# Router columns in the scores' product, values in products and banks of their own, ranks in the softmax's bank

## The chip, the cores and the metric

The kernel runs on one NeuronCore of a Trainium2 chip. The metric is device time in microseconds. The core has five engines with programs of their own, tied together by semaphores: TensorE (PE in the rows; PEld is its weight load), VectorE (DVE), ScalarE (ACT), GpSimd (POOL) and SyncE (SP), which here issues most of the DMA transfers. Products land in PSUM, eight banks of 512 fp32 columns each.

## The reference

x has 128 graphs of 64 nodes with 256 features, 8192 tokens in all. Two layers are computed, each a graph part and an expert part with a layer norm ahead and a residual around it. The change lies in the first graph part and in the router's logits of the first expert part:

```python
# first graph part, X = layernorm(x)
qk = X @ Wqk; q, k = jnp.split(qk, 2, axis=-1)
v = X @ Wv
agg = jnp.einsum('bij,bjd->bid', adj, k * mask[:, :, None])
w = inv_scale * mask * jnp.einsum('bid,bid->bi', q, agg)
x = x + jax.nn.softmax(w, axis=1)[:, :, None] * v
# first expert part, xt = layernorm(x) as rows
scores = jax.nn.softmax(xt @ wg + bg, axis=-1)      # 8 experts
# two experts a token, each: gelu(xt @ w1[e]) * (xt @ w3[e]) @ w2[e]
```

The second layer is three graph convolutions and an expert chosen per graph.

## The kernel before

The tokens are cut into 64 tiles of 128 (two graphs a tile), in 16 groups of four. There are three stages: A is the first graph part with the routing of the first expert part, then come 135 items of 128 rows, each through one expert, then stage C, the second layer.

**Stage A.** The scores need q.(adj k); the kernel folds both weight matrices into one, so that a tile needs z = X (Wq Wk^T), then u = adj z, then the row sums of u times X. The logits are linear in X and in v, so per tile two sets of 8 router columns of X are taken (X wg and X Wv wg, the centred wg), and VectorE puts the logits together once the norms are known. The weights zvw of a feature row hold, side by side, 256 columns for z, 256 for v and 16 router columns.

The order of work on every engine is written out by hand, in loops over groups g. On TensorE each half group i (two tiles) issues: z_and_v(2i), xn_transposes(i + 1), gate_and_adj(2i - 1), in odd halves p_to_columns(g - 1), z_and_v(2i + 1), in even halves w_to_rows(g - 1), and gate_and_adj(2i). Here

- z_and_v(t) (line 1023) multiplies the transposed tile (two blocks of 128 features, k = 0 and 1) by 512 columns into one of three banks, 2 + t % 3. An fp32 matmul stands as two records (passes) in the profile.
- gate_and_adj(t) multiplies the same transposed tile by the 16 router columns (line 1032) into bank 5 or 6 behind column 256, and then the adjacency by z (line 1037) into columns 0 to 255 of the same bank.
- w_to_rows(g) (line 1043) turns the group's scores into rows in bank 7; VectorE subtracts the maximum (sub_max), ScalarE takes the exponential (exp_w, line 836), VectorE divides (prob), and p_to_columns (line 1048) turns the probabilities back into columns, also in bank 7.
- route_ranks(part) (line 1058) counts, for a chunk of 12, 16 or 20 tiles, how many tokens each expert has got, from the mask both that VectorE makes in weigh(1). It stands in the group two after ROUTE_AT (groups 6, 10 and 15), behind gate_and_adj of the group's first tile, and writes bank 1. VectorE reads the ranks in counts and places.

ScalarE's copy_zv(t) copies z (times the mask, line 811) and v (line 814) out of the bank; between these copies stand copy_xnT (line 805, the transposed tiles), norm_x (the normalisation of the next group, line 818), exp_w and norm_x1. VectorE's dot_w(t) (line 1319) takes the row sums of the scores, and for every second tile copies the router columns of two tiles to SBUF (line 1322). Its norm statistics (lines 1300 and 1304) go to GpSimd, whose rsqrt (lines 613 to 619) makes the scale and shift that ScalarE's norm_x and norm_x1 wait for. In the same queue GpSimd splits expert weights (line 673), and from group 7 on it issues the indirect DMAs (line 642) that scatter the tokens of a routed chunk to their experts, three or four tiles a group.

TensorE waits in z_and_v(t) until v of tile t - 3 is copied, in gate_and_adj(t) for w_dot of tile t - 2 and for the copy of the router columns of that bank.

## Time and profile before

| what | value |
|---|---|
| median of three runs | 1399.48 us (1394.93 to 1406.48) |
| profiled execution, its own time | 1396.51 us |
| its span | 1394.8 us |
| TensorE busy (matmuls) | 1242.7 us, 89% |
| VectorE / ScalarE / GpSimd busy | 57% / 38% / 41% |
| stage A | about 15 to 238 us of the span |

The share of busy time is a mean over stages. In rows of the timeline the first number is the start in us from the span's start, the second how long the row (x4 is four merged instructions) took; what stands in brackets is the idle time of the engine just ahead of the row and what ended it. Matmuls overlap, so how long one takes is read from the start of one row to the start of the next.

### The profile page before, as it was taken

How to read it: one execution, taken by the hardware profiler on the slowest of the kernel's cores; microseconds unless marked ns; L12 is line 12 of the kernel's file. 1: busy time of each engine (PE TensorE's matmuls, PEld its weight loads, DVE VectorE, ACT ScalarE, POOL GpSimd, SP SyncE). 2: the span in 40 equal slices, each digit the busy share in tenths (PEclk: the TensorE clock that was granted, in tenths of full speed). 3: DMA queues.
4: the chain of work that ended last, by engine and by line, in shares of the span. 5: the costliest groups of instructions: out<-in, count | busy, mean ns of one | idle time of the engine just before them, and what ended most of it. 6: DMA issues, size and time to landing. Idle time of an engine off the chain costs nothing.

```text
span 1394.8 us, 28447 instructions
## 1 busy us (share of the span) xinstructions
PE 1242.7 (89%) x7190; PEld 1010.5 (72%) x7191; DVE 795.4 (57%) x2186; ACT 530.5 (38%) x1084; POOL 566.4 (41%) x712
## 2 busy tenths in 40 slices
PE   7989997896999966999999999995899989898974
PEld 5555553785788855888888888884777777777762
DVE  2688878577634422444444444443577777777762
ACT  4656564441223311222333223331455444454530
POOL 3545776554454476033023202004445454454300
PEclk9999999899999987999999999998999999999996
DMA  9557665554565547344234333113257676676745
GB/s 310 165 165 231 205 193 174 178 157 146 161 192 160 190 162 214 98 146 143 83 116 143 102 98 98 55 54 98 82 162 204 201 215 184 207 212 192 193 116 172
DMA packets 172356, 222.33 MB, mean 159 GB/s; under 512 B 34176, under 2 KB 131200, under 8 KB 172288
## 3 DMA queue, kind: packets, MB, share of 16 engines
q1 hardware_dynamic: 133632, 129.29, 31.4%
q0 software_dynamic: 38656, 92.30, 21.7%
q8 instruction: 23, 0.38, 0.1%
q14 instruction: 45, 0.37, 0.1%
HBM read 159.00 MB, written 62.52 MB: 159 GB/s over the span
## 4 chain that ended last, share of the span: by engine, by line
PE 47%; DVE 7%; issue 3%; DMA 1%; POOL 1%; ACT 1%; SPq 1%; DVEq 0%; POOLq 0%
PE bank L1113 26%; PE bank L1203 8%; PE bank L1189 5%; PE bank L1241 4%; PE bank L1137 3%; DVE work L1750 2%; DVE w_lo L1825 1%; PE bank L1105 1%; PE bank L1215 1%; POOL work L754 1%; DVE st L1765 1%; DVE work L1757 1%; DVE w_lo L1831 1%; ACT xg L944 1%; DMA work<-xs_dram 0%
## 5 line engine op out<-in xcount | busy, mean ns | idle before, releaser
L881 ACT ACTIVATE hsT_hi<-bank 128x512 fp32r<-128x512 f32 x135 | 80.7, 598 | 375.4 <-PE bank L1137 372.4
L1674 DVE TENSOR_TENSOR work<-bank,work 128x512 f32<-128x512 f32 x135 | 93.4, 692 | 179.0 <-PE bank L1113 89.1
L1113 PE MATMUL bank<-w_hi,xsT_hi 128*128 x540 | 182.7, 420 | 0.0
L1203 PE MATMUL bank<-gw_sb,work 128*128 128x256 f32 x768 | 181.3, 386 | 0.0
L1113 PE MATMUL bank<-w_lo,xsT_hi 128*128 x540 | 171.0, 398 | 0.0
L1113 PE MATMUL bank<-w_hi,xsT_lo 128*128 x540 | 168.5, 393 | 0.0
L666 POOL DMA_DIRECT2D w_hi<-in_w x48 | 35.6, 758 | 298.2 <-PE bank L1113 296.3
L1203 PEld LDWEIGHTS bank<-gw_sb,work 128*128 128x128 f32 x768 | 141.7, 191 | 17.8 <-ACT work L939 0.2
L754 POOL DMA_INDIRECT work<-ys_dram,slot_now x128 | 124.2, 970 | 49.4 <-issue 36.0
L642 POOL DMA_INDIRECT xs_dram<-xg,slot_now x128 | 126.3, 987 | 38.2 <-issue 33.1
L1667 DVE TENSOR_TENSOR hsT_lo<-bank,hsT_hi 128x512 fp32r<-128x512 f32 x135 | 93.4, 692 | 76.6 <-ACT hsT_hi L881 75.7
L1023 PE MATMUL bank<-work 128*128 128x512 f32 x256 | 127.1, 620 | 0.4 <-issue 0.4
L673 POOL TENSOR_TENSOR w_lo<-work,w_hi 128x1024 fp32r<-128x1024 f32 x48 | 113.5, 2383 | 34.2 <-issue 32.2
L1113 PEld LDWEIGHTS bank<-w_lo,xsT_hi 128*128 128x128 f32 x540 | 103.1, 191 | 23.9
L1113 PEld LDWEIGHTS bank<-w_hi,xsT_lo 128*128 128x128 f32 x540 | 102.5, 190 | 24.4
L876 ACT ACTIVATE work<-bank 128x512 f32<-128x512 f32 x135 | 80.7, 598 | 95.5 <-PE bank L1113 95.5
L613 POOL TENSOR_TENSOR ve<-mv,cst 128x4 f32<-128x4 f32 x64 | 13.5, 211 | 244.7 <-DVE mv L1772 151.1
L1680 DVE COPY work<-bank 128x256 f32<-128x256 f32 x135 | 57.3, 425 | 97.3 <-PE bank L1113 97.3
L1750 DVE TENSOR_TENSOR work<-bank,gb_sb 128x512 f32<-128x512 f32 x96 | 65.0, 688 | 73.0 <-PE bank L1203 72.5
L1113 PEld LDWEIGHTS bank<-w_hi,hsT_hi 128*128 128x128 f32 x540 | 83.0, 190 | 26.4 <-issue 16.3
L1113 PEld LDWEIGHTS bank<-w_hi,xsT_hi 128*128 128x128 f32 x540 | 93.3, 193 | 11.4
L1113 PE MATMUL bank<-w_hi,hsT_hi 128*128 x540 | 87.7, 285 | 13.3 <-DVE hsT_lo L1667 13.3
(187 smaller groups left out, 2239.9 us busy)
## 6 DMA issues: line engine op xcount, KB each, us to landing
work<-in_we SPq DMA_DIRECT2D x128, 256.0 KB, 3.0
work<-in_w POOLq DMA_DIRECT2D x48, 512.0 KB, 4.4
w_hi<-in_w POOLq DMA_DIRECT2D x48, 512.0 KB, 5.6
work<-xs_dram SPq DMA_DIRECT2D x135, 128.0 KB
ys_dram<-work SPq DMA_DIRECT2D x135, 128.0 KB
work<-in_x SPq DMA_DIRECT2D x16, 512.0 KB, 5.5
x_dram<-work SPq DMA_DIRECT2D x16, 512.0 KB, 3.0
n_dram<-work SPq DMA_DIRECT2D x16, 512.0 KB, 3.4
```

What stands on the lines that cost most here:

```text
L642: pool.indirect_dma_start(xs_dram, IndirectOffsetOnAxis(ap=at, axis=0), xg[:, q % 2, j], None).then_inc(scattered[q % 2], 16)
L673: pool.tensor_tensor(in_ring(w_lo, w, slot), w_raw[w], in_ring(w_hi, w, slot).bitcast(F32), ALU.subtract).then_inc(lo_done, 1)
L754: pool.indirect_dma_start(yg[:, g.slot, j, c], None, ys_dram, IndirectOffsetOnAxis(ap=at, axis=0)).then_inc(yg_in[g.slot], 16)
L876: act.activation(g_sb[:, i.slot], bank[2 + i.slot][:, :], ACT.Gelu).then_inc(gelu_done, 1)
L881: act.activation(hsT_hi[:, i.slot], bank[0][:, :], ACT.Copy).then_inc(hsT_hi_ready, 1)
L1023: mm = pe.matmul(bank[2 + t % 3][:, :], xnT[:, t % GT, k], zvw[:, k, 0:2 * D], start=(k == 0), stop=(k == KD - 1))
L1113: mm = pe.matmul(to, a[:, k * P:(k + 1) * P], w[:, ds(w_columns + k * n, n)], start=(a is hi and w is w_hi and k == 0), stop=(a is lo and ...
L1189: mm = pe.matmul(bank[pair][:, (j * KD + k) * P:(j * KD + k + 1) * P], src[:, 2 * pair + j, k * P:(k + 1) * P], adj_sb[:, g.slot, 2 * pair ...
L1203: mm = pe.matmul(bank[2 + pair][:, j * D:(j + 1) * D], hT[:, 2 * pair + j, k], gw_sb[:, layer, k], start=(k == 0), stop=(k == KD - 1))
L1667: dve.tensor_tensor(hsT_lo[:, i.slot], bank[0][:, :], hsT_hi[:, i.slot].bitcast(F32), ALU.subtract).then_inc(hsT_ready, 1)
L1674: dve.tensor_tensor(h_sb[:, i.slot], bank[4 + i.slot][:, :], g_sb[:, i.slot], ALU.mult).then_inc(h_done, 1)
L1750: dve.tensor_tensor(part, bank[2 + pair].rearrange("p (j n) -> p j n", j=2), gb_sb[:, layer].unsqueeze(1).to_broadcast([P, 2, D]), ALU.add ...
```

## The change

- zvw's columns change places: 256 for z, then the 16 router columns, then 256 for v (V0 = 272 is where v begins).
- z_and_v(t) makes two products: z with the router columns, 272 columns, into bank 2 or 3, and v, 256 columns, into bank 4 or 1. Each waits for the copies of tile t - 2 out of its own bank.
- gate_and_adj becomes times_adj_a: the 16-column product is gone.
- ScalarE's copy_zv copies z, then the 16 router columns (new), then v. VectorE's copy of the router columns is gone; logits waits for ScalarE's instead.
- route_ranks of the first three chunks writes bank 7 from column 160 on, and stands half a group later, behind times_adj_a of the group's second tile and ahead of p_to_columns. It waits for VectorE to be done with the score rows of that bank (w_sub_done), and w_to_rows of the same group waits until the ranks are read.

```diff
@@ -54,6 +54,7 @@
 ITEMS = 2 * TILES + MOST_PAD
 PART_ITEMS = (FI, ITEMS - FI)
 ROWS = (E0 * REGION_T + MOST_PAD) * P
+V0 = D + 2 * E0
 WEIGHTS = 2 * KD * F0 + KF * D
 LOADS = 2 * E0
 EPS = 1e-5
...
@@ -284,7 +285,8 @@
         bank56 = ctx.enter_context(nc.psum_tensor("bank56", [P, 2, 512], F32))
         bank += [bank56[:, 0], bank56[:, 1]]
         bank.append(ctx.enter_context(nc.psum_tensor("bank7", [P, 512], F32)))
-        route_bank = (bank[1], bank[1], bank[1], bank[7])
+        z_bank, v_bank = (bank[2], bank[3]), (bank[4], bank[1])
+        RANKS = 160
 
 
         consts_in = sem("consts_in")
...
@@ -807,11 +810,13 @@
 
             def copy_zv(t):
 
-                act.wait_ge(zv_mm, t + 1)
-                act.activation(z_sb[:, t % GT], bank[2 + t % 3][:, 0:D], ACT.Copy, scale=mask[:, t:t + 1]
+                act.wait_ge(zg_mm, t + 1)
+                act.activation(z_sb[:, t % GT], z_bank[t % 2][:, 0:D], ACT.Copy, scale=mask[:, t:t + 1]
                                ).then_inc(z_ready, 1)
+                act.activation(xv_wg[:, t], z_bank[t % 2][:, D:V0], ACT.Copy).then_inc(xv_ready, 1)
+                act.wait_ge(v_mm, t + 1)
                 wait(act, x1_done, t // GT - 1)
-                act.activation(v_sb[:, t // GT % 2, t % GT], bank[2 + t % 3][:, D:2 * D], ACT.Copy
+                act.activation(v_sb[:, t // GT % 2, t % GT], v_bank[t % 2][:, 0:D], ACT.Copy
                                ).then_inc(v_ready, 1)
 
             def norm_tile(dst, src, rstd, shift, t):
...
@@ -1018,19 +1023,20 @@
 
             def z_and_v(t):
                 pe.wait_ge(xnT_ready, t // 2 + 1)
-                wait(pe, v_ready, t - 2)
+                wait(pe, xv_ready, t - 1)
                 for k in range(KD):
-                    mm = pe.matmul(bank[2 + t % 3][:, :], xnT[:, t % GT, k], zvw[:, k, 0:2 * D],
+                    mm = pe.matmul(z_bank[t % 2][:, 0:V0], xnT[:, t % GT, k], zvw[:, k, 0:V0],
                                    start=(k == 0), stop=(k == KD - 1))
-                mm.then_inc(zv_mm, 1)
-
-            def gate_and_adj(t):
+                mm.then_inc(zg_mm, 1)
+                wait(pe, v_ready, t - 1)
+                for k in range(KD):
+                    mm = pe.matmul(v_bank[t % 2][:, 0:D], xnT[:, t % GT, k], zvw[:, k, V0:V0 + D],
+                                   start=(k == 0), stop=(k == KD - 1))
+                mm.then_inc(v_mm, 1)
+
+            def times_adj_a(t):
 
                 wait(pe, w_dot, t - 1)
-                wait(pe, xv_read, t // 2)
-                for k in range(KD):
-                    pe.matmul(bank56[:, t % 2, D:D + 2 * E0], xnT[:, t % GT, k], zvw[:, k, 2 * D:2 * D + 2 * E0],
-                              start=(k == 0), stop=(k == KD - 1))
                 g = t // GT
                 pe.wait_ge(z_ready, t + 1)
                 pe.wait_ge(adj_in[g % 2], 32 * (g // 2 + 1))
...
@@ -1040,6 +1046,9 @@
             def w_to_rows(g):
                 pe.wait_ge(w_dot, GT * (g + 1))
                 wait(pe, p_col_done, g)
+                for part in range(CHUNKS - 1):
+                    if g == ROUTE_AT[part] + 2:
+                        pe.wait_ge(rank_read, part + 1)
                 pe.matmul(bank[7][0:GT, 0:P], w_col[:, GT * g:GT * (g + 1)], ident, start=True, stop=True
                           ).then_inc(w_row, 1)
 
...
@@ -1053,9 +1062,14 @@
                 pe.wait_ge(both_ready, part + 1)
                 wait(pe, rank_read, part)
                 n = CHUNK_T[part] * E0
+                if part < CHUNKS - 1:
+                    pe.wait_ge(w_sub_done, ROUTE_AT[part] + 2)
+                    to = bank[7][:, RANKS:]
+                else:
+                    to = bank[7]
                 a = both[:, 0:CHUNK_T[part], :].rearrange("p t e -> p (t e)")
                 for c, triangle in enumerate(("ones", "before")):
-                    mm = pe.matmul(route_bank[part][:, c * n:(c + 1) * n], const_of(triangle), a, start=True, stop=True)
+                    mm = pe.matmul(to[:, c * n:(c + 1) * n], const_of(triangle), a, start=True, stop=True)
                 mm.then_inc(ranks_mm, 1)
 
             xn_transposes(0)
...
@@ -1079,17 +1093,17 @@
                 if i + 1 < 2 * GROUPS:
                     xn_transposes(i + 1)
                 if i >= 1:
-                    gate_and_adj(2 * i - 1)
+                    times_adj_a(2 * i - 1)
+                if i % 2 and g - 2 in ROUTE_AT:
+                    pe.wait_ge(consts_in, 16 * CONSTS)
+                    route_ranks(ROUTE_AT.index(g - 2))
                 if i % 2 and g >= 1:
                     p_to_columns(g - 1)
                 z_and_v(2 * i + 1)
                 if i % 2 == 0 and g >= 1:
                     w_to_rows(g - 1)
-                gate_and_adj(2 * i)
-                if i % 2 == 0 and g - 2 in ROUTE_AT:
-                    pe.wait_ge(consts_in, 16 * CONSTS)
-                    route_ranks(ROUTE_AT.index(g - 2))
-            gate_and_adj(2 * i + 1)
+                times_adj_a(2 * i)
+            times_adj_a(2 * i + 1)
             w_to_rows(GROUPS - 1)
             p_to_columns(GROUPS - 1)
             pe.wait_ge(tabled, 1)
...
@@ -1318,8 +1332,6 @@
                 u = bank56[:, t % 2, 0:D]
                 dve.tensor_tensor_reduce(u, u, xn[:, t // GT % 2, t % GT], mask_s[:, t:t + 1], 0.0, ALU.mult, ALU.add,
                                          w_col[:, t:t + 1]).then_inc(w_dot, 1)
-                if t % 2:
-                    dve.tensor_copy(xv_wg[:, t - 1:t + 1, :], bank56[:, :, D:D + 2 * E0]).then_inc(xv_read, 1)
 
             def sub_max(g):
                 rows = bank[7][0:GT, 0:P].rearrange("j (g n) -> j g n", g=2)
...
@@ -1371,7 +1383,7 @@
                     self.t0, self.T = CHUNK_T0[part], CHUNK_T[part]
                     self.at = slice(0, self.T)
                     self.all = slice(self.t0, self.t0 + self.T)
-                    self.bank = route_bank[part]
+                    self.bank = bank[7][:, RANKS:] if part < CHUNKS - 1 else bank[7]
                     self.a, self.b, self.c, self.p, self.both = (
                         v[:, self.at, :] for v in (r_a, r_b, r_c, r_p, both))
                     self.pick = [pick[:, c, self.at, :] for c in range(2)]
...
@@ -1386,6 +1398,7 @@
                 def logits(self):
 
                     dve.wait_ge(rstd2_done, (self.t0 + self.T) // GT)
+                    dve.wait_ge(xv_ready, self.t0 + self.T)
                     dve.wait_ge(consts_in, 16 * CONSTS)
                     step(dve.tensor_tensor(self.k, ve1[:, self.all], rstd1[:, self.all], ALU.mult))
                     step(dve.tensor_tensor(self.k, self.k, rstd2[:, self.all], ALU.mult))
```

The places in which zvw's columns are filled follow the new layout, and the semaphores are renamed to match.

On TensorE, in group 6, around the first chunk's ranks, before (bank and work are PSUM and the big SBUF tile):

```order
L1023 MATMUL bank<-work 128x512 x2
L1043 MATMUL bank<-cst,w_col 4x128
L1032 MATMUL bank<-work 128x16 x2
L1037 MATMUL bank<-work 128x256
L1058 MATMUL bank<-work,cst 128x96 x2
L1023 MATMUL bank<-work 128x512 x2
L1015 MATMUL bank<-cst,work 128x128 x4
L1032 MATMUL bank<-work 128x16 x2
L1037 MATMUL bank<-work 128x256
L1048 MATMUL bank<-cst,w_prob 128x4
L1023 MATMUL bank<-work 128x512 x2
```

The same place now:

```order
L1033 MATMUL bank<-work 128x256 x2
L1052 MATMUL bank<-cst,w_col 4x128
L1043 MATMUL bank<-work 128x256
L1028 MATMUL bank<-work 128x272 x2
L1033 MATMUL bank<-work 128x256 x2
L1020 MATMUL bank<-cst,work 128x128 x4
L1043 MATMUL bank<-work 128x256
L1072 MATMUL bank<-work,cst 128x96 x2
L1057 MATMUL bank<-cst,w_prob 128x4
L1028 MATMUL bank<-work 128x272 x2
L1033 MATMUL bank<-work 128x256 x2
```

The 512-column product is split in 272 and 256 columns, the 128x16 rows are gone, and the rank product (128x96) has moved from behind the group's first adjacency product to behind its second.

On ScalarE, the copies of group 1's first tiles, before:

```order
L805 ACTIVATE work<-bank 128x512
L818 ACTIVATE work<-work,shift,rstd 128x256 x2
L811 ACTIVATE work<-bank,mask 128x256
L814 ACTIVATE work<-bank 128x256
L836 ACTIVATE w_exp<-w_sub 4x128
L811 ACTIVATE work<-bank,mask 128x256
```

And now:

```order
L808 ACTIVATE work<-bank 128x512
L823 ACTIVATE work<-work,shift,rstd 128x256 x2
L814 ACTIVATE work<-bank,mask 128x256
L816 ACTIVATE work<-bank 128x16
L819 ACTIVATE work<-bank 128x256
L841 ACTIVATE w_exp<-w_sub 4x128
L814 ACTIVATE work<-bank,mask 128x256
L816 ACTIVATE work<-bank 128x16
```

Between the copy of z (with the mask) and that of v stands a 128x16 copy for every tile.

## Rows read from the trace of the kernel before

**Rows 1.** Windows: stretch, length, busy of PE, PEld, DVE, ACT, POOL, clock, DMA, GB/s.
```profile
32.70:82.00 49.30, 49.30 (x211) 29.45 (x210) 35.96 (x153) 31.22 (x73) 24.36 (x39) 1.00 0.66 198
82.00:99.50 17.50, 15.48 (x54) 9.04 (x52) 14.68 (x54) 9.40 (x24) 7.16 (x13) 0.80 0.38 113
114.50:139.00 24.50, 24.50 (x105) 14.69 (x104) 20.16 (x87) 16.07 (x38) 15.57 (x25) 1.00 0.60 182
169.50:238.00 68.50, 59.34 (x249) 34.48 (x248) 54.44 (x218) 37.27 (x90) 49.86 (x71) 1.00 0.59 186
15.00:238.00 223.00, 206.12 (x836) 121.26 (x836) 166.12 (x678) 127.93 (x299) 135.80 (x201) 0.98 0.66 205
```

**Rows 2.** Timeline, PE: first and last of five w_to_rows.
```profile
32.68 0.38 PE L1043 MATMUL bank<-cst,w_col 128*4 128x128 f32 x2
...
81.78 0.38 PE L1043 MATMUL bank<-cst,w_col 128*4 128x128 f32 x2
```

**Rows 3.** Timelines of POOL, ACT and PE: waits of stage A's second half.
```profile
168.50 0.19 POOL L613 TENSOR_TENSOR ve<-mv,cst 128x4 f32<-128x4 f32 x1 [1.18 <-DVE mv L1304]
...
175.52 0.20 POOL L613 TENSOR_TENSOR ve<-mv,cst 128x4 f32<-128x4 f32 x1 [5.15 <-DVE mv L1304]
...
199.58 1.09 ACT L818 ACTIVATE work<-work,shift,rstd 128x256 f32<-128x256 f32 x2 [4.79 <-POOL shift L619]
...
200.72 0.66 PE L1015 MATMUL bank<-cst,work 128*128 128x128 f32 x4 [1.81 <-ACT work L818]
...
241.23 0.20 POOL L613 TENSOR_TENSOR ve<-mv,cst 128x4 f32<-128x4 f32 x1 [5.16 <-DVE mv L1304]
```

**Rows 4.** Chain that ended last: its first step.
```profile
524.16 2.39 DMA xs_dram<-xg,slot_now
```

**Rows 5.** Timeline, PE: start, us, operation, count; one steady tile and its neighbour.
```profile
39.23 0.51 PE L1032 MATMUL bank<-work 128*128 128x16 f32 x4
39.59 0.68 PE L1037 MATMUL bank<-work 128*128 128x256 f32 x2
40.11 1.88 PE L1023 MATMUL bank<-work 128*128 128x512 f32 x4
41.83 0.60 PE L1015 MATMUL bank<-cst,work 128*128 128x128 f32 x4
```

**Rows 6.** Chain that ended last: start, us, what; stage C's weight product.
```profile
982.45 3.47 PE bank L1203 x16
```

**Rows 7.** Groups by form, 15 to 238: busy us, mean ns, idle before.
```profile
L814 ACT ACTIVATE work<-bank 128x256 f32<-128x256 f32 x64 | 23.9, 373 | 0.0
...
L1322 DVE COPY work<-bank 128x32 f32<-128x32 f32 x31 | 5.8, 187 | 0.0
```

**Rows 8.** Timelines of PE and DVE, first routing chunk: [idle before <-releaser].
```profile
99.72 0.28 DVE L1327 TENSOR_REDUCE w_max<-bank 4x2 f32<-4x128 f32 x1 [1.43 <-PE bank L1043]
...
103.03 0.66 PE L1058 MATMUL bank<-work,cst 128*128 128x96 f32 x4 [2.28 <-DVEq L1444]
...
106.79 0.49 DVE L1319 CUSTOM_DVE_ANT_0 bank<-bank,work,mask_s 128x256 f32<-128x256 f32 x1 [0.85 <-PE bank L1037]
```

**Rows 9.** Timelines of PE and DVE, second and third routing chunk.
```profile
156.52 1.19 PE L1058 MATMUL bank<-work,cst 128*128 128x128 f32 x4 [1.20 <-issue]
...
161.82 0.49 DVE L1319 CUSTOM_DVE_ANT_0 bank<-bank,work,mask_s 128x256 f32<-128x256 f32 x1 [2.35 <-PE bank L1037]
...
232.63 0.49 DVE L1319 CUSTOM_DVE_ANT_0 bank<-bank,work,mask_s 128x256 f32<-128x256 f32 x1 [2.20 <-PE bank L1037]
```

**Rows 10.** Timelines of POOL, DVE and PE, group 5.
```profile
82.97 2.36 POOL L673 TENSOR_TENSOR w_lo<-work,w_hi 128x1024 fp32r<-128x1024 f32 x1
...
83.24 2.20 DVE L1409 TENSOR_TENSOR work<-work,r_k 128x96 f32<-128x96 f32 x1
...
85.77 0.26 DVE L1421 TENSOR_TENSOR work<-work,top 128x96 f32<-128x96 f32 x1
...
88.29 0.58 PE L1048 MATMUL bank<-cst,w_prob 4*128 4x4 f32 x2 [2.02 <-DVE w_prob L1338]
```

More of the change, by code:

```diff
@@ L325, in program @@
         xnT_ready = sem("xnT_ready")
-        zv_mm = sem("zv_mm")
+        zg_mm = sem("zg_mm")
+        v_mm = sem("v_mm")
         z_ready = sem("z_ready")
@@ L330, in program @@
         w_dot = sem("w_dot")
-        xv_read = sem("xv_read")
+        xv_ready = sem("xv_ready")
         w_row = sem("w_row")
@@ L459, in _ @@
             load_x(1)
-            load(zvw[:, :, D:2 * D], by_k(wv), zv_w_in)
+            load(zvw[:, :, V0:V0 + D], by_k(wv), zv_w_in)
             load(wvT_stage, by_k(wvT), zv_w_in)
@@ L1070, in _ @@
                     mm = pe.matmul(bank[1][:, (1 + b) * E0:(2 + b) * E0], wvT_stage[:, k, b * P:(b + 1) * P],
-                                   zvw[:, k, 2 * D:2 * D + E0], start=(k == 0), stop=(k == KD - 1))
+                                   zvw[:, k, D:D + E0], start=(k == 0), stop=(k == KD - 1))
             mm.then_inc(wvg_mm, 1)
@@ L1586, in _ @@
             for k in range(KD):
[L1587 removed]
+                ins = dve.scalar_tensor_tensor(out=zvw[:, k, D:D + E0], in0=bank[1][:, 0:E0], scalar=-1.0 / D,
                                                in1=wg0_sb[:, k], op0=ALU.mult, op1=ALU.add)
@@ L1591, in _ @@
             for b in range(KD):
-                ins = dve.tensor_copy(zvw[:, b, 2 * D + E0:2 * D + 2 * E0], bank[1][:, (1 + b) * E0:(2 + b) * E0])
+                ins = dve.tensor_copy(zvw[:, b, D + E0:V0], bank[1][:, (1 + b) * E0:(2 + b) * E0])
             ins.then_inc(wvg_ready, 1)
```

1 line of the change is left out of this document (removed).

## The prediction

> **What bounds the kernel now.** I first read the busy times by stretch. The change touches only stage A, about 15 to 238 us. There TensorE is busy for 206 of 223 us at a granted clock of 0.98 [rows 1]. The mean hides different limits. In the stretch from 32.7 to 82 and in that from 114.5 to 139, TensorE never idles [rows 1]. The row transposes w_to_rows, one per group, start at 32.68 and at 81.78, four groups apart: 12.27 us for a group of four tiles [rows 2]. Around the routing steps VectorE sets the pace: from 82.0 to 99.5 it is busy 14.7 of 17.5 us, and the clock is down to 0.80 [rows 1]. From about 177 us on GpSimd sets it: its wait of 5.15 us at 175.52 is its last one in stage A before 235 us, and the normalisations that it feeds reach ScalarE 4.79 us late at 199.58, which stops TensorE for 1.81 us at 200.72 [rows 3].
>
> What stage A saves reaches the end only if the expert stage follows it rigidly. The chain that ended last starts at a scatter that lands from 524.16 on [rows 4]. These scatters stand in GpSimd's program behind weight loads that wait for TensorE's own expert items, and those start after stage A, so I take the later stages as moving with it, unchanged.
>
> **The change, part by part.**
>
> *TensorE, one tile.* Now z and v take four 512-column passes (two matmuls, two passes each), 40.11 to 41.83 = 1.72 us; the router's 16 columns four short ones, 39.23 to 39.59 = 0.36; the adjacency product two 256-column ones, 39.59 to 40.11 = 0.52 [rows 5]. Together 2.60 us. Of the router's passes nearly all is the load of the 128x128 weights, which so short a stream can't cover. Afterwards the same weights serve 272 columns, and v has four passes of 256. The nearest row for such passes back to back is stage C's weight product: 16 in 3.47 us, 0.217 each [rows 6]. So 4 x 0.217 x 272/256 = 0.92 and 4 x 0.217 = 0.87. The adjacency product costs 0.52 as now, or 0.43 (two at 0.217) if its weight load hides behind a full-length pass instead of following a 16-column one. New tile: 2.22 to 2.31; saved 0.29 to 0.38. I take 0.35, near the upper end, because in every group both adjacency products of a pair follow passes of 128 or more columns. The other bound is that passes of this length don't hide their weights: at the adjacency product's own 0.26 a pass, eight cost 2.08, just what 1.72 + 0.36 cost now, and nothing is saved.
>
> *VectorE.* The 128x32 copy of router columns goes, 0.187 us every second tile [rows 7]: 0.37 a group, which counts only where VectorE sets the pace.
>
> *ScalarE.* One 128x16 copy per tile comes in. No row shows its size. Above: the 128x256 copy, 0.373, sixteen times as wide. Below: nothing but the issue of an instruction, say 0.1. VectorE's copy of 32 columns, 0.187, is the nearest in width [rows 7]. I take 0.2, so 13 us over 64 tiles on an engine busy for 128 of 223 us [rows 1]. Elsewhere the wait for the products covers it (dearest case 0.373, 24 us, still under the 95 us in which it idles); where GpSimd made ScalarE late [rows 3] it adds 0.2 in front of the exponential, and I charge 0.5 in all. The Trainium skill (ScalarE: Activation LUTs, What ACT_TABLE_LOAD costs) gives an activation without pointer operands 186 ns plus 0.833 ns per column, an estimate of 0.20 us here: by it a copy so narrow is nearly all fixed cost, which speaks against moving it to an engine of its own instruction; the sum would be the same.
>
> *Waits for the banks.* z and v of tile t now wait for the copies of tile t-2 instead of t-3, since each has two banks. Behind a waiting product stand the transposes and the adjacency product, for which VectorE waits. In a steady group the copies of a tile end before the next tile's product ends, so a tile of slack remains: nothing.
>
> *The rank products.* Now TensorE waits 2.28 us for the router's both-mask at 103.03 with the next tile's product queued behind it, and VectorE then waits 0.85 for its adjacency product at 106.79 [rows 8]. In the next routing chunk TensorE waits 1.20 and VectorE 2.35; in the third VectorE waits 2.20 [rows 9]. The change moves the ranks behind one more tile's products, about 3 us later. The mask is ready by then, and these waits go. What is late next is p_to_columns behind them, by two short products. The added wait for rank_read lies ahead of a transpose that waits for later VectorE work anyhow: nothing.
>
> **The sum.** Up to 81.78: 20 tiles at 0.35 = 7.0. Groups 5 and 6, VectorE's: two groups of copies 0.74, the 0.85, and 0.6 of the 1.43 that VectorE waits at 99.72 [rows 8], which a shorter TensorE stream shortens; half of group 7, 0.7. That makes 9.9 by about 120 us, where GpSimd begins to scatter. From there to 177 the VectorE and TensorE side could gain 0.7 + 1.4 (groups 7, 8) + 0.37 + 2.72 (groups 9, 10) + 0.9 = 6.1; GpSimd can follow by its own waits, 1.18 + 5.15 = 6.3 [rows 3]. So 16.0. From 177 to 215 GpSimd is pinned: nothing. Groups 14 and 15: 0.37 + 2.20. Total 18.6, less 0.5 for ScalarE, less 1.0 because TensorE idles longer in VectorE's groups and loses more clock there: 17.
>
> The profiled execution has a span of 1394.8 and took 1396.51; the sum gives a span of 1377.8 and 1379.5. The median of the three runs stands 3 us above the profiled one; I forecast 1381.
>
> **The rivals.**
>
> *GpSimd keeps its time.* Each scatter unit costs the same whatever TensorE does. If the scatters are pinned from 122 us rather than from 177 (the waits of 1.18 and 5.15 [rows 3] close without moving what follows), only the 9.9 of the start and about 1 at the end pass: -11, 1387. For it: from 175.52 to 241.23 GpSimd waits for nobody [rows 3]. Against: both waits are for VectorE, whose work moves.
>
> *The passes don't get cheaper* (0.26 each, above). Then only waits and copies count, 0.74 + 0.85 + 0.6 + 0.37 + 2.72 + 2.57 less ScalarE's 0.5: -7, 1391. Against it: stage C's 0.217.
>
> *Slower: TensorE falls to half clock in VectorE's and GpSimd's groups.* It did for part of the stretch from 82.0 to 99.5, clock 0.80 [rows 1], with a wait of 2.02 us in it [rows 10]; with less work it idles more. A group needs some 10.9 us at 2.4 GHz and 21.8 at 1.2. From 81.78 to 238 eleven groups take 156 us, 14.2 each, so a group wholly at half clock costs 7.6. From three such groups on the kernel is slower than before; four give 1381 + 30 = 1411. Against: from 169.5 to 238 TensorE idles 9 of 68.5 us and the clock stays at 1.00 [rows 1].
>
> *More than forecast.* VectorE's product at 83.24 takes 2.20 us beside GpSimd's split of 2.36 at 82.97; the same shape at 85.77 takes 0.26 [rows 10]. This one makes the probabilities late, and TensorE's 2.02 wait and the clock loss (0.20 of 17.5 = 3.5 us) follow. If another timing takes the two apart, 1.9 + 3.5 more, -22 to -23: 1375. Against: the split waits for a statistic that VectorE finishes at the same place of its own program. By the Trainium skill (SBUF — State Buffer, Who interferes with whom) such a pair takes turns at a shared port for a whole instruction; by that rule, the trace agrees, and this rival stands or falls with the order in which both start.
>
> **How the numbers follow.** Forecast 0.52 (its own range 1377 to 1385); GpSimd pinned 0.17; passes no cheaper 0.13; more than forecast 0.12; slower 0.06. The range from 1372 to 1394 takes in all but the slow case and tails. Faster by over 1% (under 1385.5, about what a measurement of this kernel can tell from no change): most of the forecast and the larger gain, 0.62; within 1%: 0.33; slower: 0.05.
>
> **What would show it.** Four passes of 272 columns in 0.92 us and of 256 in 0.87, the adjacency product in under 0.5; a group of 10.9 us where it was 12.27; no wait of TensorE ahead of the ranks; VectorE's waits of 0.85, 2.35 and 2.20 gone; GpSimd's first wait-free stretch starting some 10 us earlier and its last stage-A scatter some 16. Passes at 0.26, new waits of TensorE for ScalarE's copies, or long stretches at half clock would make it wrong; so would expert items that don't start 17 us earlier.

## The result and the profile after

The changed kernel takes 1396.18 us (median of 12 runs, 1384.81 to 1403.29) against 1401.47 us for the kernel before (12 runs beside them): a ratio of 0.9946, interval 0.9921 to 0.9970. Two later sets gave 1393.07 against 1400.32 (0.9940, 0.9914 to 0.9965) and 1392.36 against 1399.94 (0.9925, 0.9891 to 0.9958). So the change is worth 5 to 8 us, where 18.5 were forecast (1381 against the 1399.5 then known); it stays within 1%. The profiled execution took 1397.78 us, span 1395.3, mean granted clock 0.948 (before: 0.962).

Windows of the changed kernel (stretch, length, busy of PE, PEld, DVE, ACT, POOL, clock, DMA, GB/s); [rows 1] are the same view of before:

```profile
15.00:238.00 223.00, 187.28 (x845) 147.20 (x844) 175.19 (x681) 135.47 (x369) 138.86 (x209) 0.92 0.68 212
28.30:77.20 48.90, 44.85 (x210) 35.19 (x210) 37.41 (x145) 31.96 (x89) 24.89 (x40) 0.97 0.80 240
77.20:93.40 16.20, 12.55 (x53) 9.76 (x54) 14.61 (x52) 8.88 (x25) 6.02 (x10) 0.89 0.36 106
177.00:227.00 50.00, 41.48 (x168) 31.97 (x167) 37.24 (x143) 26.63 (x74) 37.93 (x55) 0.87 0.55 178
```

Where TensorE never idled it now does: four groups take 48.9 us, hardly less than the 49.1 of [rows 2], with 4 us idle. The mean clock between 15 and 238 us fell from 0.98 to 0.92; taken only up to the last w_to_rows, at 227.2 us, it is 0.94.

A steady tile on TensorE, in the timeline:

```profile
33.23 1.03 PE L1033 MATMUL bank<-work 128*128 128x256 f32 x4
34.09 0.59 PE L1043 MATMUL bank<-work 128*128 128x256 f32 x2
34.52 1.08 PE L1028 MATMUL bank<-work 128*128 128x272 f32 x4
35.44 1.03 PE L1033 MATMUL bank<-work 128*128 128x256 f32 x4
36.30 0.60 PE L1020 MATMUL bank<-cst,work 128*128 128x128 f32 x4
```

From start to start z takes 0.92, v 0.86, the adjacency product 0.43: 2.21 us against 2.60 [rows 5]. The saving of 0.39 a tile, 25 us over 64, is all there. What TensorE waited for between 15 and 238 us (the waits by cause: total, times, longest), before:

```profile
PE bank L1043 <- DVE w_col L1319: 4.3, 3, 1.8
PE bank L1048 <- DVE w_prob L1338: 3.6, 3, 2.0
```

and after:

```profile
PE bank L1052 <- DVE w_col L1333: 15.5, 10, 2.7
PE bank L1057 <- DVE w_prob L1350: 11.5, 9, 3.1
```

TensorE's own time has turned into waits for VectorE's scores (w_col) ahead of w_to_rows, and for its probabilities.

### The profile page after: what moved, and what is told of

The parts are those of the page before. It is cut to its first block, busy times and chain, and to the rows that moved or that the text cites. A ratio compares the mean times of both kernels' runs of the same rounds, so it can differ in the third digit from the quotient of the medians.

```text
span 1395.3 us, 28476 instructions
## 1 busy us (share of the span) xinstructions
PE 1229.4 (88%) x7190; PEld 1043.8 (75%) x7191; DVE 798.3 (57%) x2154; ACT 535.0 (38%) x1148; POOL 566.0 (41%) x712
## 4 chain that ended last, share of the span: by engine, by line
PE 46%; DVE 8%; issue 3%; POOL 2%; DMA 1%; SPq 1%; ACT 1%; DVEq 0%; POOLq 0%
PE bank L1127 26%; PE bank L1217 7%; PE bank L1203 5%; PE bank L1255 3%; PE bank L1151 3%; DVE work L1763 2%; POOL work L757 2%; DVE w_lo L1838 1%; PE bank L1119 1%; PE bank L1229 1%; DVE work L1770 1%; DVE st L1778 1%; DVE w_lo L1844 1%; ACT xg L949 1%; DVE mv L1785 0%
## 5 line engine op out<-in xcount | busy, mean ns | idle before, releaser
L1203 PE MATMUL bank<-work,xg 128*128 128x128 f32 x512 | 70.3, 293 | 31.9 <-ACT xg L949 31.8
```

Source lines behind the costliest of these rows:

```text
L1203: mm = pe.matmul(bank[pair][:, (j * KD + k) * P:(j * KD + k + 1) * P], src[:, 2 * pair + j, k * P:(k + 1) * P], adj_sb[:, g.slot, 2 * pair ...
```

## The experiments

Four lengths, read from each kernel's one profile, carry the comparison. A: from the first to the last (16th) start of w_to_rows; A and W are differences of starts rounded to 0.1 us. W: between two of GpSimd's weight loads in the expert stage (290.29 and 330.67 us before, 280.49 and 326.28 after). Wait: TensorE's idle time ahead of stage C's first product. C: from that product to the end. The same stage A took 193.7 to 198.9 us in four profiles after the change and 205.5 to 210.7 in three before it, so a difference of 2 or 3 us in one profile's A shows nothing by itself. Times are medians; ratio and 95% interval are to the kernel before in the same set.

| kernel | us | ratio, interval | A | W | wait | C |
|---|---|---|---|---|---|---|
| before | 1401.5 | | 205.5 | 40.4 | 17.04 | 416.1 |
| before_again | 1400.3 | 0.9999, 0.9970 to 1.0028 | 208.9 | 40.8 | 16.81 | 415.7 |
| changed | 1396.2 | 0.9946, 0.9921 to 0.9970 | 198.9 | 45.8 | 15.06 | 425.8 |
| after_again | 1393.1 | 0.9940, 0.9914 to 0.9965 | 194.6 | 45.9 | 15.07 | 428.1 |
| after_third | 1392.4 | 0.9925, 0.9891 to 0.9958 | 193.7 | 45.7 | 15.09 | 427.3 |
| move_only | 1391.2 | 0.9924, 0.9891 to 0.9957 | 201.5 | 41.4 | 16.99 | 424.2 |
| move_only_again | 1393.0 | 0.9939, 0.9910 to 0.9967 | 201.3 | 41.8 | 17.32 | 419.5 |
| ranks_back | 1403.2 | 1.0005, 0.9975 to 1.0036 | 200.7 | 46.0 | 15.07 | 426.0 |
| pe_extra | 1401.1 | 0.9992, 0.9963 to 1.0021 | 199.4 | 45.9 | 15.13 | 426.2 |
| ve_extra | 1401.2 | 0.9986, 0.9958 to 1.0013 | 200.8 | 46.0 | 15.08 | 432.6 |
| ve_extra_before | 1411.0 | 1.0073, 1.0040 to 1.0106 | 215.5 | 40.7 | 16.32 | 421.0 |
| x_early | 1388.0 | 0.9904, 0.9871 to 0.9937 | 192.4 | 45.7 | 15.05 | 425.3 |
| thin_splits | 1388.4 | 0.9909, 0.9879 to 0.9939 | 187.4 | 45.9 | 15.08 | 425.4 |
| split4 | 1383.4 | 0.9865, 0.9833 to 0.9897 | 191.9 | 40.0 | 15.08 | 426.0 |
| split4_before | 1394.1 | 0.9938, 0.9909 to 0.9966 | 207.8 | 39.4 | 16.15 | 420.3 |
| best | 1382.7 | 0.9854, 0.9814 to 0.9894 | 189.9 | 40.7 | 15.12 | 425.5 |
| best_old_products | 1388.4 | 0.9889, 0.9843 to 0.9935 | 198.3 | 41.3 | 16.47 | 415.5 |
| hold_after | 1390.9 | 0.9918, 0.9888 to 0.9948 | 195.8 | 45.6 | 16.93 | 420.4 |
| hold_before | 1404.4 | 1.0027, 0.9993 to 1.0060 | 210.7 | 41.7 | 18.59 | 429.2 |
| best_hold | 1380.5 | 0.9855, 0.9817 to 0.9893 | 190.1 | 41.2 | 17.00 | 419.7 |

### The change taken apart: pe_extra, move_only, ranks_back

pe_extra gives TensorE its 16-column passes back, in the changed kernel:

```diff
             def times_adj_a(t):
                 wait(pe, w_dot, t - 1)
+                for k in range(KD):
+                    pe.matmul(bank56[:, t % 2, D:V0], xnT[:, t % GT, k], zvw[:, k, D:V0],
+                              start=(k == 0), stop=(k == KD - 1))
```

> The changed kernel with four extra 16-column passes per tile ahead of the adjacency product (the same passes as before the change, results unused): TensorE's tile grows by about 0.36 us, 23 us over 64 tiles, and the rest of the change stays. Theory A (after the change VectorE sets the pace in most groups, and TensorE waits 24 us for its w_col and w_prob in stage A): TensorE's slack takes up about half of it; the last w_to_rows starts at 236 to 240 instead of 227.2, and the time is about 1402 to 1406, 0.5% over the changed kernel, near the kernel before. Rival B (TensorE is still the bound): the last w_to_rows at about 250, the time 15 us or more over the changed kernel. Rival C (the saving on TensorE never counted, the gain came from waits and copies alone): under 3 us over the changed kernel, still faster than before.

A came out at 199.4 us, against 193.7 to 198.9 for three profiles of the changed kernel (195.8 more in hold_after, whose stage A is the same; mean of the four 195.8). Its steady tile, in the timeline:

```profile
37.04 1.03 PE L1033 MATMUL bank<-work 128*128 128x256 f32 x4
37.91 0.52 PE L1041 MATMUL bank<-work 128*128 128x16 f32 x4
38.27 0.68 PE L1046 MATMUL bank<-work 128*128 128x256 f32 x2
38.78 1.08 PE L1028 MATMUL bank<-work 128*128 128x272 f32 x4
39.70 1.03 PE L1033 MATMUL bank<-work 128*128 128x256 f32 x4
```

The adjacency product, again behind 16-column passes, is back at 0.51 us, so a tile takes 2.66 (37.04 to 39.70): 0.45 more than in the changed kernel and even 0.06 more than before the change. That is some 29 us of TensorE work, not the 23 that were expected. It cost 3.6 us of stage A (its end lay at 230.6 us, not at the 236 to 240 that theory A expected), and 5 to 9 us of time. Rivals B and C fall; the saving on TensorE counts even less than theory A had it. The clock took part in this: from 15 us to the last w_to_rows the mean granted clock was 0.99 in pe_extra and 0.94 to 0.96 in the four profiles of the changed stage A, and TensorE's busy time rose by 18.6 us only (202.4 against 183.8 on the mean). So the 3.6 us are the price of the extra work less what the higher clock gave back; no run takes the two apart.

move_only is the kernel before with route_ranks standing where the change puts it, and nothing else:

```diff
                     gate_and_adj(2 * i - 1)
+                if i % 2 and g - 2 in ROUTE_AT:
+                    pe.wait_ge(consts_in, 16 * CONSTS)
+                    route_ranks(ROUTE_AT.index(g - 2))
...
                 gate_and_adj(2 * i)
-                if i % 2 == 0 and g - 2 in ROUTE_AT:
-                    pe.wait_ge(consts_in, 16 * CONSTS)
-                    route_ranks(ROUTE_AT.index(g - 2))
```

> The kernel before with the rank products alone moved half a group later (bank 1 stays theirs, products and copies as before). Theory A: the waits of 2.28, 1.20, 0.85, 2.35 and 2.20 us around the ranks go, and stage A ends 2 to 5 us earlier than 238.2; time 0 to 4 us under the kernel before. Rival D (the move itself harms, because p_to_columns and the chunk's counts come later): stage A no shorter, time equal or above the kernel before.

It did more than expected: 1391.2 us, as fast as the whole change. Its A is 7.0 us shorter than the mean of before, before_again and hold_before (208.4). In a second set:

> The move of the rank products alone, again. Its 1391.2 us lay under the whole change although its stage A ended 9 us later than the changed kernel's. Theory H (what the new products gain in stage A is given back in stage C by TensorE's clock): 1389 to 1394 again, within 3 us of the changed kernel, with stage C at 424 us or less in the profile. Rival (the 1391 was a lucky set of runs): 1396 or more, between the kernel before and the changed one.

1393.0 us: the move alone equals the whole change. ranks_back is the other half: the changed kernel with the ranks half a group earlier, still in bank 7.

> The changed kernel with the rank products put back behind the adjacency product of the group's third tile, half a group earlier, still in bank 7. Theory A: TensorE waits for the mask again ahead of the ranks (2 to 3 us in each of three chunks) and VectorE behind it; stage A ends 3 to 6 us later than in the changed kernel, and the time is 3 to 6 us above it, near the kernel before. Rival: VectorE sets the pace anyhow and the wait costs under 2 us.

It took 1403.2 us, no gain at all over the kernel before and 7 to 11 us above the changed kernel, more than expected. The waits ahead of the ranks are back. Timeline of ranks_back, PE:

```profile
98.11 0.66 PE L1072 MATMUL bank<-work,cst 128*128 128x96 f32 x4 [3.08 <-DVEq L1457]
...
151.04 1.20 PE L1072 MATMUL bank<-work,cst 128*128 128x128 f32 x4 [1.62 <-DVEq L1457]
...
224.15 0.78 PE L1072 MATMUL bank<-work,cst 128*128 128x160 f32 x4 [1.78 <-DVEq L1457]
```

and of the changed kernel:

```profile
97.45 0.66 PE L1072 MATMUL bank<-work,cst 128*128 128x96 f32 x4 [0.46 <-issue]
...
150.45 0.61 PE L1072 MATMUL bank<-work,cst 128*128 128x128 f32 x4
...
221.09 0.71 PE L1072 MATMUL bank<-work,cst 128*128 128x160 f32 x4
```

What VectorE waits for the adjacency product between 95 and 238 us (total, times, longest) follows the ranks' place, whatever the products. Before the change, in the changed kernel, in move_only and in ranks_back:

```profile
DVE bank L1319 <- PE bank L1037: 7.3, 7, 2.3
DVE bank L1333 <- PE bank L1043: 2.8, 4, 1.4
DVE bank L1319 <- PE bank L1037: 3.3, 6, 0.8
DVE bank L1333 <- PE bank L1043: 7.2, 3, 3.3
```

So of the 12.6 us by which A shrank (208.4 to 195.8), 7.0 are the ranks' place and 5.6 the products and copies, if one starts from move_only (201.4); from ranks_back (200.7) it is 4.9 and 7.7. Either is right within the spread of the profiles: each half is worth 5 to 8 us of stage A. In the time they differ. The move alone gains 7 to 9 us, the products alone (ranks_back) nothing: all kernels that have them, and whole splits on GpSimd, lose 5 us again in column W, and in C they are longer too. The next sections are on these two losses.

### How much VectorE sets the pace: ve_extra, ve_extra_before

Both put one more VectorE instruction ahead of each dot product, in the changed kernel and in the one before:

```diff
+                dve.tensor_reduce(extra[:, t:t + 1], xn[:, t // GT % 2, t % GT, 0:128], AX.X, ALU.add)
                 dve.tensor_tensor_reduce(u, u, xn[:, t // GT % 2, t % GT], mask_s[:, t:t + 1], 0.0, ALU.mult, ALU.add,
```

> The changed kernel with one extra VectorE instruction per tile in stage A (a 128x128 reduction into an unused column, estimated 0.2 us), put ahead of the tile's dot product. 64 of them are 13 us. Theory A (VectorE sets the pace in most groups after the change): 8 to 12 us more, both at the last w_to_rows (235 to 240) and in the time. Rival B (TensorE is the bound): under 4 us more.

> The kernel before with the same extra VectorE instruction per tile (13 us in all). Theory A: there TensorE's stream set the pace in about half of the groups, so 3 to 7 us more than the kernel before, clearly less than the same instruction costs the changed kernel. Rival B: under 4 us in both kernels. Rival E (VectorE set the pace already before the change): 8 us or more here too.

The instruction took 272 ns, 17.4 us in all. It cost the changed kernel 5.0 us of A and 5 to 9 us of time, and the kernel before 7.1 us of A and 10 us of time. Theory A expected it to cost the changed kernel clearly more; it doesn't. VectorE's work counted before the change as well (rival E), and after it counts for no more. Neither 29 us on TensorE nor 17 on VectorE come through in full in the changed kernel. My reading, which no run shows by itself, is that its stage A hangs on the turn of hands from tile to tile (product, dot product, rows, softmax, columns), in which each engine waits for the other in turn, and not on one engine's total. "VectorE is the bound", as theory A had it, is too simple.

### Two waits that the saving ran into: x_early, thin_splits, split4, split4_before

VectorE's longest wait in the early groups of the changed kernel, in its timeline:

```profile
36.44 1.40 DVE L1314 BATCH_NORM_STATS2 st<-work 128x6 f32<-128x256 f32 x4 [5.91 <-DMA work<-in_x]
```

It waits for the fourth group of x, which stands in SyncE's queue behind the constants and the zero fills. x_early issues it ahead of them:

```diff
             load_adj_a(1)
+            load_x(3)
             for dst, src in (
...
-                if g + 3 < GROUPS:
+                if 1 <= g and g + 3 < GROUPS:
                     load_x(g + 3)
```

> The changed kernel with the load of the fourth group of x put ahead of the constants and zero fills in the queue. Theory A: VectorE's wait of 5.91 us at 36.44 us for that load goes, the second to the third w_to_rows take about 11 us instead of 14.75 between their starts, so stage A ends 2 to 3 us earlier, and the time falls by as much or less. Rival: the load is late by the traffic and not by its place; the wait stays at 3 us or more and nothing changes.

The wait is gone, w_to_rows starts at 28.3, 39.0, 49.8 and 60.5 us, and the time is 1388.0 us, 4 to 8 less than the changed kernel's, more than the 2 to 3 expected.

The other wait is GpSimd's splits of expert weights. thin_splits leaves nearly all of the six in stage A out, and with them what the low parts of two experts' weights add to the result:

```diff
-                    split((g - 1) // 3, (g - 1) // 3, (g - 1) % 3)
+                    split((g - 1) // 3, (g - 1) // 3, (g - 1) % 3, 16)
```

> The changed kernel with the six splits of stage A (w_lo of the first two experts) cut from 1024 columns to 16 and w_lo cleared once by VectorE ahead of stage A; what those experts' low parts add is left out. It prices what the stage A splits cost VectorE. Theory F: stage A ends 5 to 9 us earlier than 227.2 (of 14 us of splits VectorE meets about half), the rest as in the changed kernel. Rival: under 2 us earlier, the splits lie beside slack.

The 16 stands for columns 0 to 15 alone. A fell to 187.4 us, 8.4 under the mean, and the time to 1388.4. split4 leaves nothing out and cuts each split into four instructions:

```diff
-                pool.tensor_tensor(in_ring(w_lo, w, slot), w_raw[w], in_ring(w_hi, w, slot).bitcast(F32),
-                                   ALU.subtract).then_inc(lo_done, 1)
+                for c in range(0, KD * F0, KD * F0 // 4):
+                    part = slice(c, c + KD * F0 // 4)
+                    ins = pool.tensor_tensor(in_ring(w_lo, w, slot)[:, part], w_raw[w][:, part],
+                                             in_ring(w_hi, w, slot)[:, part].bitcast(F32), ALU.subtract)
+                ins.then_inc(lo_done, 1)
```

> The changed kernel with each of GpSimd's 128x1024 weight splits cut into four of 128x256, in stage A and in the expert stage. Theory F (a VectorE instruction that starts beside a split waits for the whole of it, 1.8 to 2.4 us, and VectorE sets the pace): the longest such VectorE instruction falls to about 0.9 us, stage A ends 2 to 5 us earlier, the 5.4 us lost between the weight loads of 280 and 326 us shrink to 1 to 3, and the time falls by 4 to 8 us against the changed kernel. Rival G (what VectorE loses beside a split is its share of a port, whatever the piece): the sum of the stretches stays, and the time with it, within 2 us.

> The kernel before with GpSimd's splits in four pieces and nothing else. The split of 7.09 us at 295.57 there meets one VectorE instruction only (1.86 us at 296.24) and stage A is TensorE's in more groups, so the gain is smaller than the 9.6 us it brought the changed kernel: 2 to 6 us, 1395 to 1398. Rival (the pieces help GpSimd's and VectorE's later work whatever the order): 8 us or more here too, and then the splits don't explain what the change lacked.

split4 takes 1383.4 us, 9 to 13 less than the changed kernel; the same edit gains 7 in the kernel before; both are more than expected. The difference lies where the expert stage had lost 5.4 us (column W). Timelines of the changed kernel there, POOL, DVE and PE:

```profile
284.44 7.11 POOL L676 TENSOR_TENSOR w_lo<-work,w_hi 128x1024 fp32r<-128x1024 f32 x3 [0.59 <-issue]
...
285.17 1.80 DVE L1445 SCALAR_TENSOR_TENSOR work<-top,work 128x128 f32<-128x128 f32 x1
287.01 2.35 DVE L1448 SCALAR_TENSOR_TENSOR work<-work 128x128 f32<-128x128 f32 x1
...
290.00 1.70 DVE L1456 TENSOR_TENSOR work<-work 128x128 f32<-128x128 f32 x1
...
292.76 1.22 PE L1127 MATMUL bank<-w_hi,hsT_hi 128*128 x4 [4.45 <-DVE hsT_lo L1680]
```

of the kernel before:

```profile
294.99 0.28 DVE L1432 SCALAR_TENSOR_TENSOR work<-top,work 128x128 f32<-128x128 f32 x1
295.30 0.29 DVE L1435 SCALAR_TENSOR_TENSOR work<-work 128x128 f32<-128x128 f32 x1
...
296.24 1.86 DVE L1443 TENSOR_TENSOR work<-work 128x128 f32<-128x128 f32 x1
...
295.57 7.09 POOL L673 TENSOR_TENSOR w_lo<-work,w_hi 128x1024 fp32r<-128x1024 f32 x3 [1.91 <-DMA w_hi<-in_w]
...
299.17 0.91 PE L1113 MATMUL bank<-w_hi,hsT_hi 128*128 x4 [1.03 <-DVE hsT_lo L1667]
```

and of split4:

```profile
277.99 8.60 POOL L678 TENSOR_TENSOR w_lo<-work,w_hi 128x256 fp32r<-128x256 f32 x12 [0.62 <-issue]
...
278.71 0.84 DVE L1448 SCALAR_TENSOR_TENSOR work<-top,work 128x128 f32<-128x128 f32 x1
279.58 0.71 DVE L1451 SCALAR_TENSOR_TENSOR work<-work 128x128 f32<-128x128 f32 x1
...
280.93 0.81 DVE L1459 TENSOR_TENSOR work<-work 128x128 f32<-128x128 f32 x1
...
282.80 0.78 PE L1130 MATMUL bank<-w_hi,hsT_hi 128*128 x4 [0.94 <-DVE hsT_lo L1683]
```

VectorE's steps of the last routing chunk stand 4.7 us behind the weight load in both kernels (285.17 - 280.49; 294.99 - 290.29). The split stands 5.3 us behind it before and 3.95 after, since the weights had landed sooner. So it was a little late for two of these VectorE instructions, and is now ahead of them: 0.28 and 0.29 us become 1.80 and 2.35, and TensorE's wait 4.45 instead of 1.03. With pieces the same instructions take 0.7 to 0.8 and W is back at 40. Not every VectorE instruction is stretched: the reduction between two of them, which has one input, takes its usual 0.28 us while the splits of the changed kernel run:

```profile
289.39 0.28 DVE L1453 TENSOR_REDUCE r_k<-work 128x16 f32<-128x128 f32 x1
```

By the Trainium skill (SBUF — State Buffer, Who interferes with whom) the port pair that the two engines share is an exclusive lock, and a VectorE instruction with two inputs in SBUF contends for it with a GpSimd instruction that reads SBUF; by that rule shorter instructions shorten the wait, and the trace agrees, with 0.28 us for the one-input instruction and 1.70 to 2.35 for those with two. Rival G falls.

### Both repairs, with the new and the old products: best, best_old_products

> The changed kernel with both repairs: splits in four pieces and the fourth load of x put early. They act at different places (8.6 us of split4's gain lie before the load near 519, x_early's in group 1), so they should add up: last w_to_rows at 218 to 221, the load near 519 at 502 to 506, the time 1378 to 1381, 0.983 to 0.986 of the kernel before. Rival: both give the same VectorE time back and the second adds under 2 us.

> The kernel before with the rank products moved half a group later, splits in four pieces and the fourth load of x early: everything but the split of z and v into two products, ScalarE's copies and the banks. Theory A: with VectorE's stalls shorter, the old TensorE tile of 2.60 us (12.27 us a group) is the bound again in most groups; stage A ends about 8 to 11 us later than in the kernel with the new products, and the time is 4 to 9 us above it. Rival (the new products are worth nothing, as the 1391 us of the move alone against 1393 to 1396 of the whole change suggest): within 3 us of it.

best took 1382.7 us, best_old_products 1388.4. A differs by 8.4 us (189.9 and 198.3), as theory A expected, so with the stalls gone the new products' saving does come through in stage A; in the time it is 5.7 us, with intervals that overlap, as C gives 10 us back in these profiles. In A the two repairs nearly add up (3.9 for split4, 3.4 for x_early, 5.9 for both); in the time best lies 2 us above what was expected and hardly under split4 alone (1383.4), a difference smaller than the intervals.

### Stage C: after_again, after_third, hold_after, hold_before, before_again, best_hold

> The changed kernel itself once more, beside the same runs of the kernel before. Stage A (last w_to_rows at 227) and the length of the expert stage up to the weight load near 519 repeat within 2 us, since the program's own waits set them; stage C's extra half-clock spans (1064, 1115, 1139 and 1166 us in the first profile) and its 9 us more from about 969 to the end don't repeat at the same places. Time 0.993 to 0.998 of the kernel before.

> The changed kernel a third time, beside the three kernels of this set. Theory H: stage C again takes 425 us or more from its first product to the end, as in all nine profiles of kernels with the new products (425.3 to 432.6), where the five with the old ones took 415.5 to 424.2. If it comes under 422, the difference was chance.

The ratio came out as expected and stage A's end within 2.8 us (224.9 and 224.5 against 227.2, where 2 were expected), but what was expected of stage C was wrong in after_again: its 9 us came again, and in after_third too. In ten profiles of kernels with the new products, the wait ahead of stage C's first product is 15.05 to 15.13 us and C is 425.3 us or more; in seven with the old ones it is 16.15 to 17.32 and C is 415.5 to 424.2. The program of stage C is the same in all. The gap of 10 us is overstated, though, as C is read from one execution each: the two profiled executions of the kernel before, 1396.5 and 1396.4 us, lie 5.0 and 3.9 under their medians, the three of the changed kernel 1.6 to 3.7 above theirs. On the mean C begins 11.9 us earlier after the change (978.8 to 967.0) and the medians gain 5.3 to 7.6, so in the typical execution C gives back about 4 to 7 us, an estimate from these numbers.

To test whether the wait decides it, two small GpSimd instructions were put ahead of stage C:

```diff
+            for c in range(2):
+                pool.tensor_tensor(hold[:, 4 * c:4 * c + 4], const_of("eps"), const_of("minus_half"), ALU.pow)
             for par in range(2):
                 gather_y(At4(0, par))
```

> The changed kernel with two extra small GpSimd instructions (about 1.05 us each by the same instruction in its trace) ahead of stage C's first gathers: stage C begins some 2 us later against the end of the expert items. Theory H1 (the half-clock spans of stage C hang on a small offset at its start): the granted clock of stage C changes, and the time differs from the changed kernel's by more than the 2 us in either direction. Rival H2 (they are set by stage C's own pattern, or by what ran before): clock of stage C as before, time 2 us above the changed kernel.

> The kernel before with the same two extra instructions. H1: stage C's clock changes here too, the time differs from the kernel before by more than 2 us in either direction. H2: 2 us more and the clock of stage C as in the kernel before.

Timelines of PE at stage C's first product, changed kernel:

```profile
969.53 1.86 PE L1203 MATMUL bank<-work 128*128 128x128 f32 x7 [15.06 <-ACT work L922]
```

and hold_after:

```profile
968.83 1.44 PE L1206 MATMUL bank<-work 128*128 128x128 f32 x5 [16.93 <-ACT work L925]
```

Windows over the same 360 us of stage C, before:

```profile
989.70:1349.70 360.00, 328.94 (x2110) 268.49 (x2109) 261.80 (x722) 175.14 (x333) 154.82 (x237) 1.00 0.65 185
```

the changed kernel:

```profile
980.50:1340.50 360.00, 326.11 (x2053) 266.86 (x2053) 260.18 (x721) 169.15 (x324) 155.06 (x237) 0.98 0.63 182
```

hold_after, which starts as late as before does:

```profile
979.80:1339.80 360.00, 325.69 (x2080) 265.61 (x2078) 260.73 (x722) 172.86 (x329) 154.94 (x237) 0.99 0.65 184
```

hold_before, 1.5 us later still:

```profile
995.10:1355.10 360.00, 328.96 (x2036) 268.94 (x2034) 260.07 (x722) 167.50 (x321) 154.89 (x237) 0.96 0.63 180
```

The column behind the five busy times is the granted clock: 1.00, 0.98, 0.99, 0.96. Started 1.9 us later, stage C of the changed kernel is 5 to 8 us shorter (420.4); that of the kernel before is 13 us longer (429.2). The second reading is no fair one: the profiled execution of hold_before took 1415.02 us, the longest of that kernel's 12 (1395.37 to 1415.02). And one kernel's C differs from one execution to the next: 424.2 us in the profile of move_only (1399.59 us), 419.5 in that of move_only_again (1395.18), the same kernel with waits of 16.99 and 17.32. In the medians it is -1.5 us instead of +2 and +4.5 instead of +2, and the intervals have room for rival H2's +2 in both. The last set repeated it, with a second profile of the kernel before:

> The kernel before once more, for a second profile of it: stage C's first product after a wait of 16 to 17.5 us, 415 to 424 us from it to the end, last w_to_rows at 237 to 240.

> The changed kernel with splits in four pieces, the fourth load of x early, and the two small GpSimd instructions ahead of stage C's gathers. Theory H1 (an offset of 2 us at stage C's start decides its clock): the first product of stage C comes after a wait of 16.5 to 17.5 us instead of 15.1, stage C takes 418 to 422 us instead of 425.5, and the time is 1 to 5 us below the 1382.7 of the two repairs alone. Rival: 2 us above it, 1385.

before_again: wait 16.81 and C 415.7 as expected, the last w_to_rows at 241.5, later than expected. best_hold: wait 17.00, C 419.7, time 1380.5, inside what H1 expected. It has the lowest median of the study, 20 us under the kernel before, though its ratio (0.9855) is that of best (0.9854), so that the gain of the hold itself is read from C and is not shown in the time. H1 stands on two held profiles with the new products (C 420.4 and 419.7) against ten without the hold (425.3 to 432.6): there, starting stage C 2 us later makes it shorter. For the kernel before nothing is shown. Nor is the offset all of it, as at waits of 15.05 to 15.13 us C still goes from 425.3 to 432.6. What sets TensorE's clock there, and why the new products make the wait shorter, stays open.

## Why the prediction was wrong, step by step

**TensorE's tile.** Forecast 2.22 to 2.31 us, measured 2.21, at the cheap end. ScalarE's 128x16 copy, taken as 0.2, took 0.17 and delayed nobody:

```profile
33.89 0.17 ACT L816 ACTIVATE work<-bank 128x16 f32<-128x16 f32 x1
```

The two-deep banks cost nothing that shows: among TensorE's waits between 15 and 238 us none is for ScalarE's copies out of the banks.

**"20 tiles at 0.35 = 7.0".** Wrong. In the four groups of [rows 2] the change saved 0.25 us (49.10 to 48.85) where 16 tiles should give 5.6. About 4 of it is the wait for x (x_early: 44.9 us for these groups), which TensorE's slower pace had covered in that profile of the kernel before; the rest is VectorE's group with the first logits, which at 12.3 us was just hidden behind TensorE's 12.27. The prediction took a TensorE that never idles for proof that the others had slack, and did not look at how little: next to the 10.8 us that a group would need now, VectorE's and the load's limits had to be laid side by side. The first pair of profiles makes it look worse than it is: over all profiles the four groups take 50.0 us before (49.1, 50.8, 50.2) and 47.2 after (48.9, 47.1, 46.2, 46.8), half of what was forecast, and the wait for x is there before the change too (3.03 us in before_again). Over all of stage A the 29 us of pe_extra are worth 3.6.

**The ranks' waits.** Right: the terms 0.85, 2.35 and 2.20 make 5.4, the move alone gave 7.0 of A (4.9 by ranks_back) and 7 to 9 us of time. It is the part that made the kernel faster.

**"From 177 to 215 pinned by GpSimd: nothing".** The saving stood still there (11.5 us at the twelfth w_to_rows, 170.45, and 11.6 at the fourteenth, 200.69), and ScalarE still waited for GpSimd's shift, 4.58 us at 203.26. Right in size. But there too TensorE waited for VectorE's w_col, 2.66 us at 200.69.

**Stage A's end.** Forecast 17 us earlier (18.6 before the deductions for ScalarE and the clock). The last w_to_rows starts 11.0 us earlier in the first pair of profiles (238.2 to 227.2), and 14.9 in the mean of all (240.3 over before, before_again and hold_before; 225.4 over the four with the changed stage A).

**"The later stages move with it, unchanged".** This is the step that failed most. The weight load at 525.1 came 5.8 us earlier, as W had grown by 5.4; stage C began 9.2 us earlier and was 9.7 us longer. The prediction had named the collision of VectorE and GpSimd's splits, but only for group 5, and not that a shift of one queue against the other can make a new one elsewhere. Over all profiles the 14.9 us at the end of stage A became 10.8 at that weight load and 11.9 at stage C's start, and by the medians 5 to 8 at the end. So the term that the prediction put at nothing measured 7 to 10 us; without this loss the time would have been about 1386 (1401 less 15, an estimate), close to the 1377 to 1385 forecast.

**The rivals.** None had this form. "GpSimd keeps its time" named the wrong holder; its -11 at stage A's end is what the first pair of profiles shows, by luck, as the mean is -14.9. "Slower" had the right mechanism at a wrong size: TensorE, idling more, does lose clock, from 0.96 to 0.98 up to the last w_to_rows in three profiles before to 0.94 to 0.96 in four after, which at 210 us is more than the 1.0 us deducted. It was busy in nearly all of these stretches, as in this window of the changed kernel (columns as above):

```profile
200.20:207.00 6.80, 6.31 (x17) 4.71 (x18) 4.65 (x17) 2.78 (x9) 5.74 (x9) 0.50 0.55 171
```

How much of that stage A would have waited for anyway no run shows. "More than forecast" was right that the collision is worth 9 to 13 us, but the timing alone did not take the two apart; cutting the split did. The sum itself has a slip that decides nothing: 1379.5 and 3 for the median are 1382.5, where 1381 was forecast. The upper end of the range, 1394, was drawn from cases inside stage A alone.

## What to carry to other kernels

An engine that never idles shows that it is the bound, not by how much: before a saving on it is multiplied by the number of tiles, the next engine's time per group and the next transfer's arrival have to be compared with the new pace. Where two engines share a port, an earlier stage that gets shorter shifts their instructions against each other in the later ones, so "the rest follows" needs a price of its own. Cutting a long instruction of the engine with slack into pieces (split4) gained more here than the change itself, and gained in both kernels in which it was tried.

## What the runs showed of the hardware

A VectorE instruction of 0.29 us took 2.35 beside a GpSimd instruction of 2.37 (three in 7.11 us) and 0.71 beside one of 0.72 (twelve in 8.60). The stretched instructions have two inputs in SBUF and end about when the GpSimd instruction beside them does; a reduction with one input kept its 0.28. Cutting the splits costs GpSimd 1.5 us for three splits (8.60 against 7.11).

The same program of stage C took 415.5 to 432.6 us, with a granted clock of 1.00 to 0.96 over 360 us of it. An offset of about 2 us at its start goes with part of that; another part, as the 424.2 and 419.5 us of the two move_only profiles, differs from one execution of a kernel to the next. A difference of some us in a kernel of this length can come from there and say nothing of the edit.
